# Three-step read-back of split q and k, later ternary weight setup and an earlier place for one FFN in a two-batch transformer kernel

### Which function is being tuned?

```python
def attention(x):                      # 16 heads of 8 channels, 512 tokens; three variants (rope, norms, biases)
    q, k, v = heads(x @ wqkv)
    p = softmax(q @ k.T / sqrt(8), axis=-1)
    return (p @ v) @ wo
def ternary_ffn(x):                    # 128 -> 512 -> 128
    h = layernorm(gelu(x @ absmean(W_fc))) * ln_w + ln_b
    return h @ absmean(W_proj)         # absmean: gamma = mean(|W|)+1e-6; sign(W/gamma)*min(round(|W/gamma|), 1)
def fp4_ffn(x):                        # 128 -> 352 -> 128, all operands rounded to blocks of 16 FP4 values
    h = silu(fp4(x) @ fp4(w_gate)) * (fp4(x) @ fp4(w_up))
    return fp4(h) @ fp4(w_down)
x = x + a(ln(x)); x = x + ternary_ffn(ln(x)); x = x + b(ln(x)); x = x + ternary_ffn(ln(x))
x = x + scan(ln(x)); x = x + fp4_ffn(ln(x)); x = x + c(ln(x)); x = x + fp4_ffn(ln(x))
```

### Which lines change?

The read-back of q and k, which had two steps of four head pairs, has three, of two, two and four (`READS`), each with a semaphore of its own; score tiles 0, 16 and 32 wait for them. The steps of the ternary weights' setup get planned times relative to `A_PARTS`, where the first split of q and k stands (`A_PARTS` is about 20.1 by the constants of the file), so that the first of them, planned at 14 and 18 before, come behind it. The spare time ahead of batch 0's last FFN goes from 32 to 17 planned us.

```diff
+READS = ((0, 1), (1, 2), (2, 4))
...
-    for half in range(2):
+    for i, (g0, g1) in enumerate(READS):
+        p0, p1 = g0 * GH // 2, g1 * GH // 2
         for s in range(2):
-            yield A_READ + 2.0 * half + 1.0 * s
-            if l == 0 and half == 0:
+            yield A_READ + 1.4 * i + 0.7 * s
+            if l == 0 and i == 0:
                 sp.wait_ge(k.qk_set.sem, k.qk_set_at)
             sp.wait_ge(k.parts_written[s].sem, k.parts_written[s].at(l, 3 * 16))
             for e in range(2):
-                tile, pairs = (k.Q[e], k.K)[s], HP // 2
-                rows = tile[HALF * e:HALF * e + SLOT, half * pairs:(half + 1) * pairs, :]
+                rows = (k.Q[e], k.K)[s][HALF * e:HALF * e + SLOT, p0:p1, :]
                 sp.dma_start(rows.rearrange("p h t -> p (h t)"),
-                             k.parts_dram[s, :, :, e, half * pairs * S:(half + 1) * pairs * S].rearrange("j d x -> (j d) x"))\
-                    .then_inc(k.qk_loaded[half].sem, 16)
+                             k.parts_dram[s, :, :, e, p0 * S:p1 * S].rearrange("j d x -> (j d) x"))\
+                    .then_inc(k.qk_loaded[i].sem, 16)
...
-                if n % (TILES // 2) == 0:
-                    half = k.qk_loaded[n // (TILES // 2)]
-                    pe.wait_ge(half.sem, half.at(l, 4 * 16))
+                for loaded, (g0, _) in zip(k.qk_loaded, READS):
+                    if n == g0 * GROUP_TILES:
+                        pe.wait_ge(loaded.sem, loaded.at(l, 4 * 16))
...
 def setup_pe(pe, k):
-    yield 24.0
+    yield A_PARTS + 5.4
...
 def setup_dve(dve, k):
...
-    yield 14.0
+    yield A_PARTS + 3.4
     dve.wait_ge(f.loaded, f.loads)
     for i in range(2):
         steps.done(dve.scalar_tensor_tensor(out=f.wabs[:, i, :], in0=f.raw[:, i, :], scalar=-1.0, in1=f.raw[:, i, :],
                                             op0=ALU.mult, op1=ALU.max))
-    yield 18.0
+    yield A_PARTS + 4.4
...
     steps.done(dve.tensor_reduce(f.wsum[:, :], f.wabs, AX_X, ALU.add))
...
-    yield 26.0
+    yield A_PARTS + 6.8
...
-    yield 27.0
+    yield A_PARTS + 7.0
...
-    yield 28.0
+    yield A_PARTS + 7.2
...
-    yield 30.0
+    yield A_PARTS + 8.0
...
-SPARE_0 = (-0.2, 0.3, 0.0, 0.9, -0.7, 2.1, 32.0, -10.6)
+SPARE_0 = (-0.2, 0.3, 0.0, 0.9, -0.7, 2.1, 17.0, -10.6)
...
-    k.qk_loaded = [count(f"qk_loaded_{half}", 4 * 16) for half in range(2)]
+    k.qk_loaded = [count(f"qk_loaded_{g0}", 4 * 16) for g0, _ in READS]
```

### What did one profiled run look like?

One profiled execution on the slowest core, in us unless ns is written; L12 is line 12 of the kernel. 1 busy time (PEld: TensorE's weight loads), 2 busy tenths in 40 slices (PEclk: granted clock), 3 DMA queues, 4 the chain that ended last, 5 costly groups with the idle time before them and its releaser, 6 DMA issues.

```text
span 753.0 us, 8368 instructions; the slowest of 8 cores (743.7 to 753.0 us)
## 1 busy us (share of the span) xinstructions
PE 553.9 (74%) x2755; PEld 241.5 (32%) x2755; DVE 573.2 (76%) x1117; ACT 364.5 (48%) x649; POOL 144.1 (19%) x147
## 2 busy tenths in 40 slices
PE   3169589889855788998987657466447898998665
PEld 1112122325223322332524535255323322322235
DVE  6868977866577988696649968998768886773596
ACT  2105466576730367657686324451121476677421
POOL 4600650000120001000005520544210100000111
PEclk9557999999975999999989978699676799999887
DMA  5530041000062004200000000000060023000000
GB/s 115 118 72 2 1 134 37 1 1 1 1 139 58 0 2 119 52 1 1 1 1 1 1 0 1 0 1 0 21 147 1 2 88 82 2 2 1 1 0 29
DMA packets 21820, 23.28 MB, mean 31 GB/s; under 512 B 5008, under 2 KB 19344, under 8 KB 21776
## 3 DMA queue, kind: packets, MB, share of 16 engines
q1 hardware_dynamic: 21776, 22.74, 12.5%
HBM read 12.57 MB, written 9.96 MB: 30 GB/s over the span
## 4 chain that ended last, share of the span: by engine, by line
PE 42%; DVE 31%; issue 10%; DMA 8%; ACT 5%; SPq 2%; POOL 1%; DVEq 0%; ACTq 0%; POOLq 0%
PE ps L437 10%; DVE nm L624 9%; PE ps L395 9%; PE ps_core L414 8%; DMA K<-parts 4%; DVE work L900 3%; DMA parts<-work 3%; DVE work L206 2%; PE ps L368 2%; ACT work L516 2%; PE ps L678 2%; PE ps L687 1%; DVE work L906 1%; PE ps L695 1%; DVE work L977 1%
## 5 line engine op out<-in xcount | busy, mean ns | idle before, releaser
L624 DVE TENSOR_REDUCE nm<-ps 128x1 f32<-128x512 f32 x384 | 250.2, 683 | 84.2 <-PE ps L395 81.9
L516 ACT ACTIVATE work<-ps_core 128x512 f32<-128x512 f32 x384 | 215.6, 596 | 118.7 <-PE ps_core L414 116.6
L395 PE MATMUL ps<-K,Q 112*128 112x512 bf16 x384 | 163.0, 430 | 64.5 <-DVE nm L624 32.9
L414 PE MATMUL ps_core<-Q,K 114*128 114x512 bf16 x384 | 149.2, 399 | 14.0 <-ACT work L516 9.7
L437 PE MATMUL ps<-work,vx 128*16 128x512 f32 x768 | 104.4, 616 | 2.1 <-ACT work L516 1.9
L395 PEld LDWEIGHTS ps<-K,Q 112*128 112x128 bf16 x384 | 37.8, 100 | 159.8 <-DVE nm L624 110.4
L196 POOL TENSOR_SCALAR ln_var<-ln_mv 128x4 f32<-128x4 f32 x22 | 4.8, 218 | 396.6 <-DVE ln_mv L188 328.0
L414 PEld LDWEIGHTS ps_core<-Q,K 114*128 114x128 bf16 x384 | 36.3, 99 | 114.5 <-ACT work L516 80.7
L906 DVE TENSOR_TENSOR_SCAN work<-work 128x512 f32<-128x512 f32 x32 | 53.5, 1673 | 0.9
L867 POOL TENSOR_TENSOR work<-work 128x512 f32<-128x512 f32 x32 | 40.6, 1269 | 45.3 <-DVE work L906 43.0
L778 PE MATMUL ps<-work,s_sel 96*128 96x512 bf16 x64 | 22.9, 431 | 30.8 <-DVE work L900 25.0
(11 more groups left out here) (180 smaller groups left out, 747.5 us busy)
## 6 DMA issues: line engine op xcount, KB each, us to landing
parts<-work SPq DMA_DIRECT2D x12, 384.0 KB, 3.4
Q<-parts SPq DMA_DIRECT2D x24, 192.0 KB, 4.8
K<-parts SPq DMA_DIRECT2D x24, 192.0 KB, 5.7
parts<-work SPq DMA_DIRECT2D x12, 256.0 KB, 4.1
parts<-work SPq DMA_DIRECT2D x12, 128.0 KB, 2.7
Q<-maxT SPq DMA_DIRECT2D x96, 2.0 KB
x<-in_x SPq DMA_DIRECT2D x2, 256.0 KB, 4.9
out<-x SPq DMA_DIRECT2D x2, 256.0 KB, 2.8
```

The costliest lines, as they stand in the source:

```text
L395: pe.matmul(k.bank(f % 2), k.Q[h // HP][0:PRODUCTS, h % HP, t * P:(t + 1) * P], k.K[0:PRODUCTS, h % HP, :], start=True, stop=True).then_in ...
L414: pe.matmul(k.core_bank(n % CORE_BANKS), k.K[0:ROWS, h % HP, kt * P:(kt + 1) * P], k.Q[h // HP][0:ROWS, h % HP, :], start=True, stop=True) ...
L516: act.activation(k.pr[:, u % PROBS, :], k.core_bank(u % CORE_BANKS), ACT.Exp, scale=SOFTMAX_SCALE)\
L624: dve.tensor_reduce(k.nm[:, t, g, place:place + 1], k.bank(max_bank("scores", n)), AX_X, ALU.max)\
```

### How fast was the old version?

| what | value |
|---|---|
| measured time, median of 3 (lowest to highest) | 753.32 us (752.35 to 763.0) |
| profiled execution, span of the slowest core | 753.0 us |
| spans of the 8 cores | 743.7 to 753.0 us |
| busy: PE, PEld, DVE, ACT, POOL | 553.9, 241.5, 573.2, 364.5, 144.1 us |
| chain that ended last | PE 42%, DVE 31%, issue 10%, DMA 8%, ACT 5% |
| of it `K<-parts` and `parts<-work` | 4% and 3% |
| `K<-parts`, `Q<-parts`: 24 issues each of 192 KB, median from issue to landing | 5.7 and 4.8 us |
| `parts<-work`: 128, 256, 384 KB | 2.7, 4.1, 3.4 us |

### What was expected?

Three stretches with different limits: TensorE waiting for q and k reads, VectorE in the setup, full VectorE in the tail. 11.3 + 2.2 + 4 = 17.5 us, four fifths taken, 14 us: 739 us from 753.3, range 731 to 748.

### Faster or slower?

The edit hardly moved the run time (+0.44%).

| | before | changed |
|---|---|---|
| median of 20 runs each | 757.13 us | 759.38 us |
| ratio to the kernel before, 95% interval | | 1.0044, [1.0025, 1.0064] |
| span of the slowest core in the profiled execution | 753.0 us | 756.4 us |
| core 7 in the same executions | 753.0 us | 754.9 us |
| busy on the slowest core: PE, DVE, ACT | 553.9, 573.2, 364.5 us | 556.6, 573.5, 372.0 us |

Medians are over all runs; ratios and intervals leave out the runs in which the cores of one half of the chip had a lower clock. TensorE and VectorE do the same work. ScalarE has six instructions more, worth 7.5 us.

A forecast was written before the change was run, and what follows sets the result against it.

The forecast's parts named there:

- the reads: Six attention layers, first score matmul: reading half of the 768 KB first lands about 2.5 us sooner, 11.3 us in all.
- the setup: Ternary setup ahead of the first split: two absolute-value operations moved behind it fall into VectorE's idle time, about 2.2 us.
- the earlier FFN: The tail: batch 0's last FFN fifteen planned us earlier, 8 us less closing work against 4 us delay, 4 us net.
- The cost inside the attention: Batch 1's last attention: the moved FFN's TensorE work goes between exponentials and values and delays it by some 4 us.
- The closing stretch: After batch 1's last attention, VectorE full (14.79 of 15 us): perhaps 8 us of VectorE's work leaves it.
- strongest way to end on the other side: Moved FFN's waits before batch 1's exponentials and added issues delaying rows of maxima each cost more than reads give: 757 us.

### Why was the prediction wrong?

The forecast was 739 us from 753.3, about 2% faster, with a range of 731 to 748 us; measured was 759.38 us against 757.13, 0.4% slower. It was a sum of three terms: 11.3 us from the reads, 2.2 us from the setup and 4 us net from the earlier FFN. The term that failed is the third, and it failed in sign: with that place alone the kernel took 1.0169 times the time before (interval 1.0084 to 1.0254), a loss of 12.8 us instead of a gain of 4.

**The main cause is the new place of batch 0's last FFN, which ate the gain of the rest, most of it by ScalarE's table loads.** With everything changed but this place, the kernel took 0.9889 of the time before (0.9846 to 0.9933); with the place as well, 1.0044. On one core the program was 8.8 us ahead at the last tile of the maxima (674.2 against 683.0 us) and 3.7 us behind when batch 1's last attention was done (714.15 against 710.45); on all eight cores the stretch between these two points took 39.9 us instead of 26.8 to 27.5.

**The cost inside the attention was forecast as 4 us; it was about 13** (from the last tile of the maxima to the attention's end, 40.0 us against 26.8 with the FFN's place put back). The forecast counted only TensorE's work between exponentials. It left ScalarE out. In the traces each change between Exp and Silu comes with a table load. Three of the FFN's four Silu steps landed between batch 1's last exponentials and the fourth right behind them: the loads at Exp and Silu went from eight to fourteen, 1.28 us each, on the engine that this attention then waits for. With plain copies in place of those four Silu steps, and nothing else different, the end of the attention took 32.5 instead of 40.0 us, and the kernel 0.9924 instead of 1.0044 of the time before. So the table loads are 7.5 us in the trace and 9.1 us of the measured time. The remaining 5.7 us, with no added load, are near the 4 us that the forecast gave to TensorE's work; what they are made of was not tried. All of it could be read before the run: Silu and Exp each had rows of table loads in the profile before, eight in all, and the move put one kind among the other.

The Trainium skill, "ScalarE: Activation LUTs", section "What ACT_TABLE_LOAD costs", says that each switch to another set costs 1283 ns and 1380 ns of drain besides, 2.66 us in all. The trace agrees with the load (1283 ns) and not with the drain: the Silu that began at 694.44 lasted 0.46 us, and the next load began at 694.92. By the 2.66 us of the Trainium skill six loads would cost 16 us, an estimate; the runs gave 7.5 to 9.1.

**The closing stretch gave back 1.8 us where 8 were forecast.** This is the stretch from the end of batch 1's last attention to its last addition. The forecast said that VectorE is full there (14.79 of 15 us) and that work taken from it shortens the stretch. The work did leave, by the forecast amount, but the stretch went from 39.1 only to 37.3 us. The busy time of the engines over it, in the kernel before and in the changed one:

```profile
sum 39.20, PE 25.34 PEld 17.83 DVE 33.26 ACT 9.52 POOL 8.26; mean PE 6.33 PEld 4.46 DVE 8.32 ACT 2.38 POOL 2.06
```

```profile
sum 37.20, PE 18.20 PEld 14.89 DVE 25.44 ACT 6.03 POOL 4.71; mean PE 4.55 PEld 3.72 DVE 6.36 ACT 1.51 POOL 1.18
```

VectorE (DVE) worked 7.8 us less and stood idle 5.8 us more. Part of the new idle time lies where batch 1's products and Silu steps run with none of batch 0's work left to fill VectorE (changed kernel):

```profile
728.19 0.69 DVE L256 TENSOR_TENSOR x<-x,ps 128x512 f32<-128x512 f32 x1 [2.56 <-PE ps L1026]
729.93 0.52 DVE L1079 TENSOR_TENSOR work<-work,ps 128x352 f32<-128x352 f32 x1 [1.05 <-ACT work L1040]
731.35 0.52 DVE L1079 TENSOR_TENSOR work<-work,ps 128x352 f32<-128x352 f32 x1 [0.89 <-ACT work L1040]
```

The rest is at the end, where batch 0's matmuls had been of use. TensorE over the last 36 matmuls before the final addition, in the kernel before and in the changed one (length, then busy us of PE; the sixth figure behind the length is the granted clock):

```profile
745.10:749.60 4.50, 4.26 (x36) 4.03 (x36) 0.65 (x3) 1.56 (x3) 0.00 (x0) 1.00 0.22 62
```

```profile
745.00:751.40 6.40, 6.25 (x36) 6.05 (x36) 0.00 (x0) 1.79 (x3) 0.00 (x0) 0.65 0.00 0
```

The same 36 matmuls took 4.26 us at a granted clock of 1.00 (2.4 GHz throughout) and 6.25 us at a mean of 0.65; up to 748 us it was 0.50, which is 1.2 GHz. What TensorE did before them differs, in the same order of kernels:

```profile
740.20 3.89 PE L1025 MATMUL ps<-q_dT,work 128*128 128x128 f32 x24
745.27 1.50 PE L1019 MATMUL ps<-ident,work 128*128 128x128 f32 x12 [1.17 <-DVE work L987]
```

```profile
745.12 2.79 PE L1020 MATMUL ps<-ident,work 128*128 128x128 f32 x12 [11.48 <-DVE work L988]
```

Before, batch 0's output products ran until 1.17 us ahead of batch 1's transposes; afterwards TensorE had been idle for 11.48 us, and the same 12 transposes took 2.79 instead of 1.50 us. In all the 36 matmuls took 2.0 us longer, which is part of the missing gain. The Trainium skill, "TensorE: Matmul & The Clock Gate", section "What's actually happening", says that the clock is set by how busy TensorE has been recently; these rows agree.

**Reads: right, within a wide interval.** TensorE waited 28.9 us at reads of 768 KB, and half of that read first was to give 11.3 us: 7.5 us at three long waits and 3.8 us at three short ones. With the three-step reads alone the kernel took 0.9862 of the time before (0.9814 to 0.991), 10.4 us less. On one core the short waits went away and the long ones gave 5.6 us, from 25.1 to 19.5, somewhat less than forecast. A part became new waits for the rows of maxima, issued behind the added reads (1.2 and 0.7 us; 2.3 us once in the changed kernel); the measured total holds that already.

**Setup: unsettled, and small.** The forecast was 2.2 us. With the later setup alone the ratio was 0.9989 (0.9961 to 1.0016), which neither shows the gain nor excludes it. In the trace the writes of the split were issued 1.7 us earlier and the reads behind them 0.5 us earlier: most of it went into a longer wait for the writes. What made them longer was not tested. The total of the waits for K fell from 28.9 to 20.8 us in that run without any gain in time, so such a total is no measure of what a change is worth.

The "strongest way to end on the other side" named the moved FFN as standing in order before the exponentials and gave 757 us. It ended at that place and near that size, but partly by luck: the table loads, the larger part, were not named, and the other half of that case, rows of maxima held back by more than the reads give, did not happen (2.3 us once).

### What carries over to other kernels?

Before work is moved beside other work, compare the activation functions of both, not only which engine has room: count the table loads in the profile, and how many the new order adds between two steps of the chain; here six of 1.28 us made the difference between a gain of 0.8%, with copies in place of the Silu steps, and a loss of 0.4%. A busy share close to 1 in the last stretch is no price for what is removed from it: follow the chain of the batch that ends last, and ask which of its engines will stand idle once the work is gone. When several parts are changed at once, measure each alone: the reads by themselves were 1.4% faster.

### What the hardware did that was not expected

- Moving the same FFN by only 10.5 instead of 15 planned us, which adds no table load, was as slow (1.0045, interval 1.0023 to 1.0068): the closing stretch took 46.0 us instead of 39.1. VectorE's four normalising steps, 1.11 us elsewhere, took 3.67 us while GpSimd ran two products of 1.76 and 1.38 us. The Trainium skill, "SBUF — State Buffer", section "SBUF: two separate sides", says that VectorE in some modes and GpSimd take one pair of ports by an exclusive lock, so that the one that comes second waits for the whole instruction; the 2.56 us added here agree with it, and the last of the four steps began at 714.7 us, where GpSimd's second product ended (it began at 713.34 and took 1.38).
- TensorE's idle time ahead of a short last product has a price: 12 transposes took 1.50 us soon after other matmuls, and 2.79 us after 11.48 us of idling; 7.87 us of idling ahead of batch 0's transposes in the kernel before went with 2.79 us too.
- A table load follows a 0.46 us activation after 0.02 us; nothing like a drain of its own is visible around it.
